# Four layers of dense graph attention on one core: the end of a row tile reworked (mean through TensorE, relu and exp from PSUM, divided evacuation)

### Which function is being tuned?

```python
def _gat_layer(x, adj, W, a):                       # layer 1, twice
    h = jnp.einsum('nf,hfd->hnd', x, W)
    f1 = jnp.einsum('hnd,hd->hn', h, a[:, :D])
    f2 = jnp.einsum('hnd,hd->hn', h, a[:, D:])
    e = jax.nn.leaky_relu(f1[:, :, None] + f2[:, None, :], ALPHA)
    e = jnp.where(adj[None, :, :] > 0, e, NEG)
    att = jax.nn.softmax(e, axis=-1)
    out = jax.nn.elu(jnp.einsum('hnm,hmd->hnd', att, h))
    return out.transpose(1, 0, 2).reshape(n, -1)
...
x = x + _L1_gnn_ref(...)                            # each layer: h = relu(layernorm(x)); x = x + layer(h)
```

### What does the change do?

The six steps of a tile's end are redone:

- The outputs are turned by a `matmul` with the identity in place of `transpose`, in all layers. In l1 a second, bfloat16 matmul adds the mean to rows without edges in the same PSUM bank: `none` is a 0/1 row made by VectorE from the sums, `split` holds the mean as three bfloat16 parts, made once for each attention.
- In the mid ends of l1, ScalarE reads the turned rows from PSUM and writes relu and exp with the scale applied, head by head; VectorE joins them by min(exp, 1) + relu. The three VectorE and two ScalarE passes per `r` of before go.
- In layer 0 VectorE normalises and adds from PSUM itself, two times two instructions of 256 columns.
- In l1 the reciprocal sums are made after the weights of block 2, not block 1, and all `finish` steps stand at fixed blocks (`finish_at`).
- At the last tile's end ScalarE copies banks 4, 0, 2 and VectorE banks 5, 1, 3; the four `r` are turned into four banks (7, 4, 5, 0), and VectorE normalises (in l1 all four, in l3 two of four).

```diff
+    sums_after = 2 if elu else 1
+    finish_at = {3 if elu else 2: 0, 4: 1, 6: 2, 7: 3}
+    last_banks = (7, 4, 5, 0)
...
-                for e in range(2):
-                    for h in range(nh):
-                        act.activation(att[:, r % 2, e, h * d:(h + 1) * d],
-                                       ps[:, 7 - r % 2, e * F + h * d:e * F + (h + 1) * d], ACT.Copy,
-                                       scale=den[:, 3, 2 * r + e, h:h + 1]).then_inc(s_norm, 1)
-            def elu_tail(it, r):
-                act.wait_ge(s_mn, it * TB + r + 1)
-                act.activation(neg[:], att[:, r % 2], ACT.Relu, scale=-1.0).then_inc(s_ng, 1)
-                act.wait_ge(s_ng, it * TB + r + 1)
-                act.activation(neg[:], neg[:], ACT.Exp, scale=-1.0).then_inc(s_e, 1)
+            def rows_out(it, r, bank):
...
+                for e in range(2):
+                    for h in range(nh):
+                        turned = ps[:, bank, e * F + h * d:e * F + (h + 1) * d]
+                        scale = den[:, 3, 2 * r + e, h:h + 1]
+                        columns = slice(h * d, (h + 1) * d)
+                        if elu:
+                            act.activation(att[:, r % 2, e, columns], turned, ACT.Relu, scale=scale)
+                            ins = act.activation(neg[:, r % 2, e, columns], turned, ACT.Exp, scale=scale)
+                        else:
+                            ins = act.activation(att[:, r % 2, e, columns], turned, ACT.Copy, scale=scale)
+                ins.then_inc(s_norm, 1)
...
-                for c in range(6):
+                for c in range(6) if more else (4, 0, 2):
                     act.copy(ot[:, c, :], ps[:, c, :]).then_inc(s_ev, 1)
...
+            def split_mean():
...
+                link(dve.tensor_copy(hi, mean_v[:]))
+                link(dve.tensor_tensor(rest, mean_v[:], hi, ALU.subtract))
+                link(dve.tensor_copy(mid, rest))
+                link(dve.tensor_tensor(low, rest, mid, ALU.subtract))
...
+                dve.tensor_tensor(split[:], at[:, 0], at[:, 2], ALU.add).then_inc(s_split, 1)
+            def rows_without_edges(it):
+                at_least(dve, s_ot, it * TB)
+                dve.tensor_scalar(none[:], ot[:, DEN:DEN + 2, :].rearrange("p c n -> p (c n)"), 0.0, None,
+                                  ALU.is_equal).then_inc(s_none, 1)
+            def normalise(it, r):
...
+                ins = dve.tensor_tensor(att[:, r % 2].rearrange("p b (h d) -> p b h d", h=nh), turned,
+                                        den[:, 3, 2 * r:2 * r + 2, :].unsqueeze(3).broadcast_to(wide), ALU.mult)
...
-            def blocks(it, r):
-                a = att[:, r % 2]
-                if mean:
-                    none = den[:, 1, 2 * r:2 * r + 2, :].unsqueeze(3).broadcast_to(wide)
-                    link(dve.tensor_tensor(t4, m4, none, ALU.mult))
...
-                    ins = dve.tensor_tensor(a, a, tmp[:], ALU.add)
+            def last_rows(it):
+                dve.wait_ge(s_acc, NIT)
+                for n, c in enumerate((5, 1, 3)):
+                    dve.tensor_copy(ot[:, c, :], ps[:, c, :]).then_inc(s_evd, 1)
...
+                sums(it)
+                if elu:
+                    for r in range(TB + 1):
+                        if r < TB:
+                            normalise(it, r)
+                        if r > 0:
+                            finish(it, r - 1, last_banks[r - 1])
...
+            def finish(it, r, bank):
...
+                if nh == 1:
...
+                    for e in range(2):
+                        ins = dve.scalar_tensor_tensor(rows[:, e], ps[:, bank, e * F:(e + 1) * F], den[:, 3, 2 * r + e, 0:1],
+                                                       rows[:, e], ALU.mult, ALU.add)
+                    ins.then_inc(s_norm, 1)
+                    dve.wait_ge(s_norm, it * TB + r + 1)
+                    for e in range(2):
+                        ins = dve.scalar_tensor_tensor(rows[:, e], mean_v[:], den[:, 1, 2 * r + e, 0:1], rows[:, e],
+                                                       ALU.mult, ALU.add)
...
+                elif elu:
+                    dve.wait_ge(s_norm, it * TB + r + 1)
+                    if dst is not None:
+                        dve.scalar_tensor_tensor(rows, n, 1.0, a, ALU.min, ALU.add).then_inc(s_out, 1)
                     else:
+                        link(dve.scalar_tensor_tensor(a, n, 1.0, a, ALU.min, ALU.add))
+                        dve.scalar_tensor_tensor(rows, a, -1.0, rows, ALU.add, ALU.add).then_inc(s_out, 1)
...
-                    weights(it + 1, 0, 0)
-                    weights(it + 1, 0, 1)
-                sums(it)
-                for r in range(TB):
-                    if more:
-                        for k in finish_after[r]:
-                            if k != 1:
-                                weights(it + 1, 0, k)
-                    blocks(it, r)
+                    for k in range(UN):
+                        weights(it + 1, 0, k)
+                        if k == 1 and elu:
+                            dve.wait_ge(s_ev, it * 6 + 6)
+                            rows_without_edges(it)
+                        if k == sums_after:
+                            sums(it)
+                        if k in finish_at:
+                            finish(it, finish_at[k], 7 - finish_at[k] % 2)
+                else:
+                    last_rows(it)
...
             def turn_outs(it, r):
...
                 for e in range(2):
                     b = 2 * r + e
                     for half in range(2):
-                        ins = pe.transpose(ps[:, 7 - r % 2, e * F + half * P:e * F + (half + 1) * P],
-                                           ot[:, 2 * half + b // 4, (b % 4) * P:(b % 4 + 1) * P], ident[:])
+                        ins = pe.matmul(ps[:, bank, e * F + half * P:e * F + (half + 1) * P],
+                                        ot[:, 2 * half + b // 4, (b % 4) * P:(b % 4 + 1) * P], ident[:],
+                                        start=not elu or (e == 0 and half == 0), stop=not elu, skip_group_check=True)
+                    if elu:
+                        ins = pe.matmul(ps[:, bank, e * F:(e + 1) * F], none[:, b * P:(b + 1) * P], split[:],
+                                        start=False, stop=True, skip_group_check=True)
                 ins.then_inc(s_ot, 1)
```

More of the change, by code:

```diff
@@ L544, in attend @@
     s_den, s_norm, s_out = sem("reciprocals"), sem("normalised"), sem("rows_written")
-    s_link, s_mn, s_e = sem("post_chain"), sem("before_elu"), sem("elu_exp")
-    s_ng = sem("elu_negative")
+    s_link, s_e = sem("post_chain"), sem("elu_exp")
+    s_ng, s_mn = sem("elu_negative"), sem("last_normalised")
+    s_evd, s_none, s_split = sem("evacuated_vector"), sem("rows_without_edges"), sem("mean_split")
     s_a8, s_sign, s_ed = sem("adj_8_bits"), sem("signs"), sem("edges")
@@ L558, in attend @@
         tmp = sb("tmp", [P, 2, F])
-        neg = sb("neg", [P, 2, F])
+        neg = sb("neg", [P, 2, 2, F])
         arows = sb("arows", [P, N], I32)
@@ L562, in attend @@
         w = sb("w", [P, 8, IT])
+        if elu:
+            none = sb("none", [P, 2 * BANK], BF16)
+            parts = sb("parts", [P, 2, F], BF16)
+            split = sb("split", [P, F], BF16)
         if nonzero:
@@ L628, in signs, with elu_last @@
                                    bias=raw_fj[:, bass.ds(t * UN + k, 1), h]).then_inc(s_sign, 1)
-            def normalise(it, r):
+            def rows_out(it, r, bank):
                 act.wait_ge(s_ot, it * TB + r + 1)
[L632 to L635, removed]
+                act.wait_ge(s_den, it + 1)
+                at_least(act, s_out, it * TB + r - 1)
                 for e in range(2):
                     for h in range(nh):
-                        act.activation(att[:, r % 2, e, h * d:(h + 1) * d],
-                                       ps[:, 7 - r % 2, e * F + h * d:e * F + (h + 1) * d], ACT.Copy,
-                                       scale=den[:, 3, 2 * r + e, h:h + 1]).then_inc(s_norm, 1)
-            def elu_tail(it, r):
-                act.wait_ge(s_mn, it * TB + r + 1)
-                act.activation(neg[:], att[:, r % 2], ACT.Relu, scale=-1.0).then_inc(s_ng, 1)
-                act.wait_ge(s_ng, it * TB + r + 1)
-                act.activation(neg[:], neg[:], ACT.Exp, scale=-1.0).then_inc(s_e, 1)
+                        turned = ps[:, bank, e * F + h * d:e * F + (h + 1) * d]
[7 more added lines that the diff above has]
+                ins.then_inc(s_norm, 1)
+            def elu_last(it, r):
+                act.wait_ge(s_mn, r + 1)
+                at_least(act, s_out, it * TB + r - 1)
+                act.activation(neg[:, r % 2], att[:, r % 2], ACT.Relu, scale=-1.0).then_inc(s_ng, 1)
+                act.wait_ge(s_ng, r + 1)
+                act.activation(neg[:, r % 2], neg[:, r % 2], ACT.Exp, scale=-1.0).then_inc(s_e, 1)
             act.wait_ge(s_irow, layer["irow_dmas"] * 16)
```

(129 more changed lines are left out.)

### Where does the old version spend its time?

How to read it: one execution, slowest core, us unless ns; L and a number is a source line. 1 busy time by engine, 2 the same in 40 slices (tenths; PEclk the granted TensorE clock), 3 DMA queues, 4 the chain that set the end, 5 groups by cost and what they waited for, 6 DMA issues and landing times. The chain is left out here.

```text
span 5904.8 us, 105785 instructions
## 1 busy us (share of the span) xinstructions
PE 5513.7 (93%) x38323; PEld 3160.9 (54%) x38323; DVE 5175.9 (88%) x5866; ACT 3416.8 (58%) x5932; POOL 25.9 (0%) x50
## 2 busy tenths in 40 slices
PE   7998999998999995999999999999999997899997
PEld 4444422224222224788888888888888886222222
DVE  6767888886888885899999999999999996899997
ACT  1001211112011114898989898989989893788886
POOL 0000000000000000000000000000000000000000
PEclk9999999999999997999999999999999998999999
DMA  5663556553655654444454444545454442443433
GB/s 160 189 186 121 180 202 234 211 193 111 238 203 191 214 210 90 67 57 72 55 70 57 64 62 58 71 56 74 55 73 53 60 52 63 138 127 107 129 101 100
DMA packets 400133, 701.86 MB, mean 119 GB/s; under 512 B 35553, under 2 KB 311361, under 8 KB 391617
## 3 DMA queue, kind: packets, MB, share of 16 engines
q1 hardware_dynamic: 386474, 600.45, 43.6%
q0 software_dynamic: 5760, 71.31, 3.1%
q10 hardware_dynamic: 7680, 27.15, 1.3%
HBM read 597.24 MB, written 101.55 MB: 118 GB/s over the span
## 5 line engine op out<-in xcount | busy, mean ns | idle before, releaser
L1272 PE MATMUL ps<-pair_coef,l_att_diff 121*128 121x128 f32 x16384 | 1917.5, 278 | 42.2 <-DMA l_att_diff<-krow 30.1
L1272 PEld LDWEIGHTS ps<-pair_coef,l_att_diff 121*128 121x128 f32 x16384 | 1867.7, 193 | 146.4 <-ACT x L1083 80.3
L1166 DVE SCALAR_TENSOR_TENSOR x<-pair_rowf,j_part,x 128x512 f32<-128x512 f32 x2048 | 1379.0, 744 | 67.0 <-ACT x L1083 66.6
L1073 ACT ACTIVATE l_att_diff<-pair_cj,j_part 96x256 f32 (+1 forms) x3328 | 1433.2, 502 | 0.0
L1083 ACT ACTIVATE x<-ps 128x1024 f32<-128x1024 f32 x1024 | 1037.6, 1013 | 261.6 <-PE ps L1272 261.3
L1176 DVE TENSOR_TENSOR l_att_wsum<-l_att_wsum,x 128x3072 f32<-128x3072 f32 x248 | 830.7, 3349 | 0.0
L722 DVE SCALAR_TENSOR_TENSOR l1a_att_w<-l1a_own_rowf,j_part,l1a_own_adj 128x1024 f32<-128x1024 f32 x512 | 621.6, 1278 | 73.2 <-PE ps L824 53.6
L722 DVE SCALAR_TENSOR_TENSOR l1b_att_w<-l1b_own_rowf,j_part,l1b_own_adj 128x1024 f32<-128x1024 f32 x512 | 621.5, 1279 | 72.5 <-PE ps L824 53.4
L722 DVE SCALAR_TENSOR_TENSOR l_att_w<-l_own_rowf,j_part,l_att_edges 128x1024 f32<-128x1024 f32 x512 | 623.6, 1279 | 16.2 <-DVE l_att_edges L715 10.8
L627 ACT ACTIVATE l_att_edges<-l_own_raw,j_part 128x1024 int8<-128x1024 f32 x512 | 548.1, 1153 | 93.6 <-DVE l_att_w L722 93.6
L847 PE MATMUL ps<-l_att_w,l_att_aux 128*64 128x512 f32 x2048 | 499.7, 612 | 86.2 <-DVE l_att_w L722 83.5
(11 more groups left out here) (261 smaller groups left out, 3777.9 us busy)
## 6 DMA issues: line engine op xcount, KB each, us to landing
l_own_adj<-adj_t_dram SPq DMA_DIRECT2D x256, 512.0 KB, 4.0
l1a_own_adj<-adj_t_dram SPq DMA_DIRECT2D x128, 512.0 KB, 4.1
l1b_own_adj<-adj_t_dram SPq DMA_DIRECT2D x128, 512.0 KB, 4.1
l_att_diff<-less SPq DMA_DIRECT2D x128, 512.0 KB
l1a_att_arows<-adj_dram SPq DMA_DIRECT2D x16, 2048.0 KB
less<-l1a_att_arows POOLq DMA_DIRECT2D x16, 2048.0 KB
l1b_att_arows<-adj_dram SPq DMA_DIRECT2D x16, 2048.0 KB, 9.5
less<-l1b_att_arows POOLq DMA_DIRECT2D x16, 2048.0 KB, 8.0
```

The source lines that it names most:

```text
L1073: ins = act.activation(diff[0:KD, e, g, :], columns, ACT.Relu, bias=ci[:, col:col + 1])
L1166: dve.scalar_tensor_tensor(rows, rowf[:, it % 2, h, :], knee[:, bass.ds(t * TJ + k, 1), h], rows, ALU.max, ALU.mult).then_inc(s_w, 1)
L1272: ins = pe.matmul(ps[:, 2 * (c % 2) + g // 4, col:col + P], diff[0:KM, e, c * CG + g, (k % 2) * P:(k % 2 + 1) * P], coef[:, it % 2, c * CG ...
```

### How fast was the old version?

| | before |
|---|---|
| median time | 5898.56 us |
| profiled execution, its own time | 5906.44 us |
| span of its profile | 5904.8 us |
| TensorE (PE) busy | 5513.7 us, 93% |
| VectorE (DVE) busy | 5175.9 us, 88% |
| ScalarE (ACT) busy | 3416.8 us, 58% |
| mean granted TensorE clock | 0.974 of full |

### Did it help?

The kernel now needs 1.2% less time.

The kernel after takes 5828.60 us (median of 4 runs, 5828.24 to 5830.07), the kernel before 5898.95 us (median of 4). The ratio is 0.988, with a 95% interval of 0.9863 to 0.9897: 70.35 us, or 1.2%, faster. The spans of the two profiles differ by 78.2 us (5904.8 and 5826.6), because the profiled execution of before was itself 7.5 us above its median.

What follows compares the result with a forecast made beforehand. Between tile ends it took TensorE to bound l0, l1a and l1b, and VectorE and ScalarE to bound layer 3. Gains 36 + 18 + 4 less costs 8, 1 and 4 gave 45 us, so 5853 us, range 5836 to 5872.

Steps and rivals of the forecast that it cites:

- VectorE's lag: After a mid end of l1, VectorE has fallen behind and TensorE waits for weights, about 10 us each.
- Mid ends of the two ELU attentions: Six mid ends of l1: nearly all of 10 us each goes, TensorE pays near 4, net 6 us, 36 us gained.
- What TensorE pays for it: Mid ends of l1: float32 matmuls replacing transposes, plus bfloat16 ones, cost TensorE near 4 us more per end.
- the passes: Mid ends of l1: VectorE loses time by passes of 0.69 us; the change leaves one or two per pair.
- the wait for exp: Mid ends of l1: VectorE loses time by waiting 1.43 us four times for exp.
- the wait for the sums: Mid ends of l1: VectorE loses time by waiting 3.30 us for the turned sums.
- Last ends: Ends of each attention's last tile: 18 us gained in l1a and l1b together, 4 us in l0 and l3.
- the one-head layer: Layer 0, where TensorE has no waits for VectorE: its three mid ends pay for the matmuls, 8 us lost.
- layer 3: Bound by VectorE and ScalarE, whose work at mid ends stays: 1 us lost.
- the split of the mean: In each l1 attention it costs VectorE about 3.5 us, half of it seen: 4 us lost.
- The later sums: Mid ends of l1: the sums come later, part of removing nearly all of the 10 us; no separate size given.

### Why was the prediction wrong?

The direction and the places were right, and so was VectorE's lag as the cause: I forecast 5853 us (range 5836 to 5872), so 45 us of gain, and 5828.6 us was measured, 7.4 us below the range. The step that failed is the size of the two largest gains, of the mid ends first (an attention's first three tiles end in a mid end, with the next tile beside it, and its fourth in a last end, with nothing beside it). In the profiles the change is 78.2 us, and term by term:

- **Mid ends of the two ELU attentions: 36 us forecast, 53.3 us measured.** This is the main cause of the outcome. In the kernel before, VectorE did the mean add between ScalarE's scaling and ScalarE's exp, and so waited 1.43 us for exp at each row pair, on top of three or four passes of 0.69 us; it fell behind TensorE, which it feeds. The forecast took about 10 us for each end, from TensorE's idle time at the weights alone (31.4 and 33.4 us in the two attentions). The true excess was 11.8 us for each end: with the two mean passes left out of the kernel before, a mid tile took 180.0 us (178.49 us busy, 1.5 us idle), and before they took 188.8 to 194.8 us, in all 70.6 us over six times 180.0. Idle time is 8.8 us of the 11.8, against the 10 forecast, so the idle row was not read too low. What it does not hold is that TensorE was also busy for longer, 181.06 to 182.35 us and not 178.49 for the same 1056 instructions, 3.0 us for each end. Most of that is the clock. After 3.44 us without weights the granted clock read 0.60 and then 0.50 (the lower level, 1.2 GHz), and 16 matmuls took 6.57 us in place of 3.65. Over these tiles it read 0.98 or 0.99 before and 1.00 after. A small part is not the clock: with relu and exp left out of the kernel before, a tile with 6.7 us of idle time and a granted clock of 1.00 had 179.29 us busy.
- **What TensorE pays for it: 4 us forecast for each end, 2.9 measured.** A row pair holds TensorE for 1.31 us in place of 0.58, and 11.8 - 2.9 = 8.9 us, six times, is the 53.3 us.
- **The wait, not the passes alone, did most of the harm.** With relu and exp left out of the kernel before and all VectorE passes kept, the mid tiles became 57.8 us shorter in all, and those of the first attention were 180.4 us, at the floor. (This takes 1.3 us of work for each row pair off ScalarE too, and so shortens the path of the next point.) The passes cost something only where there were four of them (182.75 us) or four and the row statistics (186.02 us). The forecast named the passes, the wait for exp and the wait for the sums side by side, with no weights. Without the wait for exp, three passes cost nothing. What they cost on top of it is not shown, since no run kept that wait and left the passes out: with the mean passes gone the wait went too. For the same reason the runs cannot divide the gain between the mean through TensorE and relu and exp from PSUM.
- **A path that I did not see.** ScalarE's first adjacency conversion of the next tile stands behind the four row pairs; its store holds the sync queue, and the sync queue loads the adjacency for VectorE. VectorE waited 6.06 us for adjacency some 20 us after the end. With that one instruction moved ahead of the row pairs, the kernel before took 5877.3 us against 5900.3, and its mid tiles were 22.1 us shorter; the same move on the kernel after shortened them by 5.5 us. So the late exp hurt twice, at VectorE and through ScalarE's tail; the 22.1 us are a part of the 70.6, and not beside them. The Trainium skill, page "TensorE: Matmul & The Clock Gate", section "Architectural detail: the array is 16× 32×32, not 1× 128×128", states that the queues of ScalarE and VectorE are strictly first in, first out. The trace agrees: the conversion ran from 1902.45 us, right behind the last exp of 1901.92 us, though ScalarE had been idle for 6.03 us just before that pair.
- **Last ends: 22 us forecast (9 each in the ELU attentions, 2 each in the others), 31.5 us measured (11.1, 12.4, 4.2 and 3.8).** With the last ends of the kernel after done like mid ends, the kernel took 5855.0 us and they were 26.7 us longer, so the new order of the last end, the divided copies, four banks and VectorE's scaling taken together, brings most of it. The forecast expected the 23.7 us of the first ELU attention to become 14 to 15; from the first copy to the last output they became 12.5 (23.6 before), and in the second attention 25.4 became 13.3. One reason is TensorE: before, it waited 3.25 us for the copies, then made 16 small matmuls in 3.00 and 3.23 us at a granted clock of 0.60 and 0.56. After, it waited 1.02 us, and the same 16 took 1.92 us at 1.00 in both attentions (in the first, the clock then fell, to 0.74 over the whole turning; in the second it stayed at 1.00). How much of the 9.5 us this is was not measured.
- **The costs were smaller than forecast:** the one-head layer lost 3.7 us and not 8 (its first mid end took 118.2 us before and after, the two others 1.87 us more); layer 3 lost 0.0 and not 1; the split of the mean cost 2.4 us and not 4, which is weakly measured: the two tiles that hold it took 467.3 to 469.5 us together in four kernels without it and 469.7 to 474.3 us in four with it. The later sums, which the forecast named among the causes, gave nothing: with the sums made after block 1, the mid tiles took 1097.4 us against 1097.3.

The errors add up: 17.3 us in the mid ends (10.6 of excess, 6.6 of TensorE's price), 9.5 in the last ends, 6.9 in the three costs, and under 1 us elsewhere, are the 33 us between 45 and 78.2. The medians differ by 70.35 us, since the profiled execution of before was 7.5 us above its median. So up to 7.9 us of these terms belong to that one execution. Even if all of them lay in the mid ends, 45 us would be left there against 36 forecast.

### What carries over to other kernels?

Where one engine feeds a saturated one, look first for the place where it waits for an answer in the middle of its own stream. Leaving out the work in the middle of that round trip (here the add between scaling and exp, with the product it adds) shortened the mid tiles by 69.1 us, and leaving out the other engine's part with its wait by 57.8 us. And price such a stretch by a tile that runs at its floor, not by the idle time at one line: the slow clock after a wait does not stand in that row, and a wait behind another queue stands there under the wrong name, as a wait for VectorE.

### What did the runs show of the hardware that was not expected?

- The granted clock fell to its lower level after single waits of 2 to 3.5 us in an otherwise full stretch, and the length of the wait alone did not tell when. 2.96 us idle in l1a was followed by 16 matmuls in 5.35 us and 3.44 us in l1b by 6.57 us, against 3.65 us at full clock. In the kernel before, of two equal waits of 2.06 us one was followed by a lower clock and the other was not:

```profile
1068.54 5.35 PE L847 MATMUL ps<-l1a_att_w,l1a_att_aux 128*64 128x512 f32 x16 [2.06 <-DVE l1a_att_w L722]
...
1257.32 1.94 PE L847 MATMUL ps<-l1a_att_w,l1a_att_aux 128*64 128x512 f32 x8 [2.06 <-DVE l1a_att_w L722]
```

  Windows over these matmuls, and over those behind a wait of 2.79 us in l1b:

```profile
1068.54:1073.89 5.35, 5.35 (x20) 1.47 (x24) 5.35 (x5) 0.26 (x1) 0.53 (x1) 0.68 0.70 294
1257.32:1261.65 4.33, 3.88 (x20) 1.04 (x24) 4.33 (x4) 0.26 (x1) 0.53 (x1) 1.00 0.58 242
1906.52:1910.85 4.33, 3.87 (x20) 1.04 (x24) 4.33 (x4) 0.00 (x0) 0.53 (x1) 1.00 0.72 299
```

- In the kernel after, TensorE waits 1.02 us at the last end of both ELU attentions, and then does the same turning. In l1a the clock fell during it, in l1b it did not:

```profile
1374.37:1380.83 6.46, 6.46 (x43) 6.25 (x44) 3.98 (x9) 1.96 (x4) 0.00 (x0) 0.74 0.01 3
2174.97:2181.43 6.46, 6.46 (x56) 6.10 (x56) 5.33 (x11) 3.11 (x6) 0.00 (x0) 1.00 0.00 0
```

- The 16 small matmuls of the sums took 1.92 us in both of these and 3.23 us in l1b before:

```profile
2239.73:2242.96 3.23, 3.23 (x17) 3.23 (x18) 0.00 (x0) 0.00 (x0) 0.00 (x0) 0.56 0.00 0
```

  The Trainium skill, page "TensorE: Matmul & The Clock Gate", section "Why this matters for your kernels", advises against idle gaps of TensorE over about 3 us between bursts of matmuls. These traces agree only in part: a lower clock stood behind waits of 2.96, 3.25 and 3.44 us, but also behind one of 2.06 us, and in l1a during the matmuls behind one of 1.02 us.
